# A transformer layer on eight cores: another order of first loads, background products placed by helper load, and diagonal masks multiplied by GpSimd

## What was changed

The first loads of x, wkv and weights get one fixed order, and the first statistics, normalizations and casts get planned times of their own; half of the wkv casts go to VectorE. Twelve instead of ten gate and up products stand ahead of K. In the attention stage the background is dealt out by an estimate of the helper engines' load for each pair. The mask goes from VectorE's list to GpSimd's, with the same operation. The stores of the last sixteen output tiles are issued by SyncE, and a residual is loaded 2.5 planned us later. A one-column `exp` runs first on ScalarE.

```diff
-NPRE = 10
+NPRE = 12
+FIRST_STAT = [9.0, 12.7, 16.3, 20.0, 33.0, 41.5, 53.5, 62.0]
+FIRST_NORM = [16.0, 20.0, 24.5, 28.5, 41.0, 49.5, 61.0, 69.5]
+FIRST_CAST = [28.2, 25.5, 28.9, 30.9, 34.5, 36.5, 43.0, 44.7,
+              48.3, 49.8, 55.0, 56.6, 63.3, 65.0, 68.5, 70.2]
+FIRST_LOADS = [("x", 0), ("x", 1), ("x", 2), ("x", 3), ("w", 0), ("wkvl", 0), ("wkvl", 1),
+               ("wkvl", 2), ("wkvl", 3), ("w", 1), ("x", 4), ("wkvl", 4), ("wkvl", 5), ("w", 2),
+               ("x", 5), ("wkvl", 6), ("wkvl", 7), ("w", 3), ("wkvl", 8), ("wkvl", 9), ("x", 6),
+               ("wkvl", 10), ("wkvl", 11), ("w", 4), ("x", 7), ("wkvl", 12), ("wkvl", 13),
+               ("w", 5), ("wkvl", 14), ("wkvl", 15), ("tab", 0)]
...
-        sk = 7.5 + 3.9 * tau if tau < 4 else max(nk - 13.0, before + 8.0)
+        sk = FIRST_STAT[tau] if tau < 8 else max(nk - 13.0, before + 8.0)
...
-        p.on(p.sp, 13.0 + 1.8 * i, "wkvl", i)
-        p.on(p.act, 33.0 + 2.0 * i, "wkvc", i)
+        p.on(p.act if i % 2 else p.dve, FIRST_CAST[i], "wkvc", i)
+    for k, load in enumerate(FIRST_LOADS):
+        p.on(p.sp, -10.0 + 0.01 * k, *load)
...
-                p.on(p.pool, p.t + 1.0, "rst", m)
+                p.on(p.sp if kind == "O" and q == 3 else p.pool, p.t + 1.0, "rst", m)
                 if m + 4 < len(RES):
-                    p.on(p.sp, p.t + 4.0, "res", m + 4)
+                    p.on(p.sp, p.t + 6.5, "res", m + 4)
...
+        def helper(n):
+
+            U, i = PAIRS[n]
+            t = 0.15 + 2.1 * (512 - pair_c0(n)) / 1000.0
+            if i >= 8 * q:
+                t += 0.46
+            if i == unit_pairs(U) - 1:
+                t += 4.6
+            return t
+
+        use = (sum(helper(n) for n in pairs) + 0.35 * total) / (att_total + total)
+
+        def share(n):
+
+            return max(0.05, helper(n) - use * 4 * (512 - pair_c0(n)) / 512 * MM)
...
             if i >= 8 * q:
-                p.on(p.dve, p.t + 1.4, "mask", n)
+                p.on(p.pool, p.t + 1.4, "mask", n)
...
-            att_done += dur
-            fill(b0 + (total - b0 - reserve) * att_done / att_total)
+            share_done += share(n) / 2
+            fill(b0 + (total - b0 - reserve) * share_done / share_total)
...
         def gpsimd_program(e):
...
+                elif kind == "mask":
+                    c0 = pair_c0(n)
+                    e.wait_ge(s_e, n + 1)
+                    v = pb3[n % 4][:, :, c0:c0 + 64]
+                    e.tensor_tensor(out=v, in0=v, in1=mask3[:, :, :],
+                                    op=ALU.mult).then_inc(s_m, 1)
...
         def scalar_program(e):
             e.wait_ge(s_ini, 2)
+            e.activation(out=warm[:], in_=n128[:], func=AF.Exp)
```

More of the change, by code:

```diff
@@ L168 @@
 RES += [("O", 3, _dt) for _dt in range(NDT)]
+NRST = len(RES) - NDT
 RES_AT = {it: m for m, it in enumerate(RES)}
@@ L210, in make_plan @@
     for tau in range(4):
-        p.t = 17.5 + 4.2 * tau
+        p.t = FIRST_NORM[tau] + 2.2
         transposes(tau)
+    p.t = 33.5
     gq = [(ht, up) for ht in range(NHT) for up in (0, 1)]
@@ L249, in make_plan @@
             p.on(p.sp, p.t - 24.0, "tab", r + 1)
-    p.on(p.sp, 41.0, "tab", 0)
     kv_end = p.t
@@ L255, in make_plan @@
         norm_key[tau] = max(T_end[tau] - 6.0, T_end[tau - 2] + 0.3 if tau >= 2 else 0.0)
-        if tau < 4:
-            norm_key[tau] = T_end[tau] - 1.5
+        if tau < 8:
+            norm_key[tau] = FIRST_NORM[tau]
     for tau in range(68):
@@ L264, in make_plan @@
         p.on(p.act, nk, "norm", tau)
-        p.on(p.sp, -10.0 + 0.1 * tau if tau < 4 else before + 0.2, "x", tau)
+        if tau >= 8:
+            p.on(p.sp, before + 0.2, "x", tau)
     for i in range(16):
-        p.on(p.sp, 13.0 + 1.8 * i, "wkvl", i)
-        p.on(p.act, 33.0 + 2.0 * i, "wkvc", i)
+        p.on(p.act if i % 2 else p.dve, FIRST_CAST[i], "wkvc", i)
+    for k, load in enumerate(FIRST_LOADS):
+        p.on(p.sp, -10.0 + 0.01 * k, *load)
     pend = []
@@ L380, in make_plan @@
         att_total = sum(4 * (512 - pair_c0(n)) / 512 for n in pairs) * MM
+        def helper(n):
[9 more added lines that the diff above has]
+            return max(0.05, helper(n) - use * 4 * (512 - pair_c0(n)) / 512 * MM)
+        share_total = sum(share(n) for n in pairs)
         reserve = 24.0
@@ L383, in make_plan @@
         more = True
-        bg_done, att_done = 0.0, 0.0
+        bg_done, share_done = 0.0, 0.0
         if q == 0:
@@ L442, in make_plan @@
     for n, it in enumerate(ITEMS):
-        cast[n] = max(used[n - 3] + 0.15, cast[n - 1] + 0.01) if n >= 3 else 21.5 + 2.0 * n
+        cast[n] = max(used[n - 3] + 0.15, cast[n - 1] + 0.01) if n >= 3 else (
+            28.3, 32.0, 40.6)[n]
         if not plain(n):
             p.on(p.dve, cast[n], "cA", n)
-            p.on(p.act, cast[n], "cB", n)
+            p.on(p.act, cast[n] + ((5.3, 7.0, 0.1)[n] if n < 3 else 0.0), "cB", n)
         if copied(n):
             p.on(p.pool, cast[n] + 2.0, "cp", n)
-        if n < 3:
-            p.on(p.sp, -5.0 + 0.1 * n, "w", n)
-        elif plain(n):
+        if n < 6:
+            continue
+        if plain(n):
             p.on(p.sp, cast[n], "w", n)
@@ L521, in build_program @@
     n128 = put("n128", [128, 1], F32, 4)
+    warm = put("warm", [128, 1], F32, 4)
     ccol = [put(f"ccol{i}", [128, 16], F32, 64) for i in range(2)]
@@ L630, in build_program @@
         s_wkl = [sem(f"wkv_ld{i}") for i in range(4)]
-        s_wkc = sem("wkv_cast")
+        s_wkc = [sem("wkv_cast_dve"), sem("wkv_cast_act")]
         s_tab = sem("ktab_ld")
@@ L663, in build_program @@
         s_rst = [sem(f"res_store{i}") for i in range(4)]
+        s_fst = [sem(f"last_store{i}") for i in range(4)]
         s_xnl = sem("xnT_ld")
@@ L785, in sync_program @@
                     if n >= 4:
-                        e.wait_ge(s_wkc, n - 3)
+                        e.wait_ge(s_wkc[n % 2], n // 2 - 1)
                     e.dma_start(out=wkvf[n % 4][:], in_=wkv_in[n * 128:(n + 1) * 128, :]
@@ L833, in sync_program @@
                     rk, q, dt = RES[n]
-                    if n >= 4:
+                    if n - 4 >= NRST:
+                        e.wait_ge(s_fst[n % 4], 16 * ((n - 4 - NRST) // 4 + 1))
+                    elif n >= 4:
                         e.wait_ge(s_rst[n % 4], 16 * (n // 4))
@@ L847, in sync_program @@
                                 ).then_inc(s_rl[n % 4], 16)
+                elif kind == "rst":
+                    rk, q, dt = RES[n]
+                    e.wait_ge(s_rev, n + 1)
+                    e.dma_start(out=outT[dt * 128:(dt + 1) * 128, q * 512:(q + 1) * 512],
+                                in_=res[n % 4][:]).then_inc(s_fst[n % 4], 16)
                 elif kind == "kv":
@@ L866, in sync_program @@
             for i in range(4):
-                e.wait_ge(s_rst[i], 16 * (len(RES) // 4))
+                e.wait_ge(s_rst[i], 16 * (NRST // 4))
+                e.wait_ge(s_fst[i], 16 * ((len(RES) - NRST) // 4))
         def gpsimd_program(e):
@@ L971, in vector_program @@
                                     op1=ALU.add).then_inc(s_y0, 1)
+                elif kind == "wkvc":
+                    e.wait_ge(s_wkl[n % 4], 16 * (n // 4 + 1))
+                    e.tensor_copy(out=wkv3[:, n, :], in_=wkvf[n % 4][:]).then_inc(s_wkc[0], 1)
                 elif kind == "rope":
@@ L1033, in vector_program @@
                     if n == 20:
-                        e.wait_ge(s_wkc, 16)
+                        e.wait_ge(s_wkc[0], 8)
+                        e.wait_ge(s_wkc[1], 8)
                     if n == 36:
@@ L1120, in vector_program @@
                     e.tensor_copy(out=ccol[n % 2][:], in_=BK[job[2]][:, 0:16]).then_inc(s_c2, 1)
[L1121 to L1126, removed]
                 elif kind == "acc":
@@ L1232, in scalar_program @@
                     e.wait_ge(s_wkl[n % 4], 16 * (n // 4 + 1))
-                    e.copy(out=wkv3[:, n, :], in_=wkvf[n % 4][:]).then_inc(s_wkc, 1)
+                    e.copy(out=wkv3[:, n, :], in_=wkvf[n % 4][:]).then_inc(s_wkc[1], 1)
                 elif kind == "kev":
@@ L1329, in tensor_program @@
                         if r == 0 and g == 0:
-                            e.wait_ge(s_wkc, dt + 1)
+                            e.wait_ge(s_wkc[dt % 2], dt // 2 + 1)
                         kmm = e.matmul(out=BK[use % 2], lhsT=wkv3[:, dt, g * 128:(g + 1) * 128],
```

## The computation

```python
xn = layernorm(x)                                   # x: 2 x 8192 x 2048
q = rope(xn @ Wq + bq); k = rope(xn @ Wk + bk); v = xn @ Wv + bv   # 16 query heads, 4 KV heads, 128 wide
scores = q @ k.T / sqrt(128) + causal_bias
attn = softmax(scores) @ v @ Wo + bo
gate = silu(xn @ dequant(wq_gate).T); up = xn @ dequant(wq_up).T   # 5632 wide, 8-bit weights
x = x + attn + (gate * up) @ dequant(wq_down).T
```

## Baseline

| | |
|---|---|
| three runs, us | 4074.5, 4183.37, 4601.53 |
| profiled execution, us | 4074.11 |
| span of its slowest core, us | 4072.6 |
| spans of all cores, us | 4045.4 to 4072.6 |
| TensorE busy | 3829.7 us (94%) |
| VectorE busy | 2848.3 us (70%) |
| ScalarE busy | 2304.9 us (57%) |
| GpSimd busy | 433.1 us (11%) |
| diagonal mask on VectorE, 128x128 bf16, x512 | median 220 ns |
| GpSimd copy of 128x2048 bf16 | mean 2016 ns |
| GpSimd tensor-scalar of 128x1 f32 (Newton step) | mean 408 ns |
| VectorE idle before `acc` (L1147), until its mask | 107.0 us, 431 times |

### Profiler output for the unedited kernel

One profiled execution on the slowest core, in us unless ns is written; L12 is line 12 of the kernel. 1 busy time (PEld: TensorE's weight loads), 2 busy tenths in 40 slices (PEclk: granted clock), 3 DMA queues, 4 the chain that ended last, 5 costly groups with the idle time before them and its releaser, 6 DMA issues.

```text
span 4072.6 us, 73222 instructions; the slowest of 8 cores (4045.4 to 4072.6 us)
## 1 busy us (share of the span) xinstructions
PE 3829.7 (94%) x20108; PEld 1794.0 (44%) x20108; DVE 2848.3 (70%) x4381; ACT 2304.9 (57%) x2269; POOL 433.1 (11%) x812
## 2 busy tenths in 40 slices
PE   4999999999888999999999999999999999999997
PEld 2444444444434444444444444444444444444443
DVE  3666666646776666666767777777768888888871
ACT  5555555534443555555545666666546677776760
POOL 2344445400000100000000000000000000000001
PEclk9999999999999999999999999999999999999999
DMA  7444544365444863335445533344455533333546
GB/s 242 151 140 148 173 162 165 132 214 183 131 121 149 285 196 98 100 92 160 148 151 178 154 103 109 103 129 142 138 146 170 176 109 111 113 108 105 148 129 170
DMA packets 210693, 598.74 MB, mean 147 GB/s; under 512 B 24960, under 2 KB 24960, under 8 KB 197120
## 3 DMA queue, kind: packets, MB, share of 16 engines
q1 hardware_dynamic: 188352, 520.64, 42.4%
q0 software_dynamic: 21952, 73.42, 5.0%
HBM read 520.56 MB, written 73.40 MB: 146 GB/s over the span
## 4 chain that ended last, share of the span: by engine, by line
PE 72%; DVE 9%; issue 8%; ACT 4%; DMA 4%; POOL 2%; DVEq 1%; SPq 0%; ACTq 0%; POOLq 0%
PE P L1370 24%; PE P L1401 13%; PE P L1462 9%; PE P L1481 9%; PE P L1417 4%; PE P L1385 4%; PE P L1331 4%; PE P L1340 4%; ACT pb L1293 1%; DVE acc L1144 1%; PE P L1313 1%; DVE st L957 1%; DVE pb L1125 1%; POOL yb L878 1%; DMA kt_scr<-kout 1%
## 5 line engine op out<-in xcount | busy, mean ns | idle before, releaser
L1370 PE MATMUL P<-xnT,wbf 128*128 128x512 bf16 x5632 | 1397.9, 381 | 44.4 <-DVE feat L1187 22.1
L1293 ACT ACTIVATE pb<-P,ccol 128x1024 bf16<-128x1024 f32 x832 | 918.0, 1110 | 568.0 <-PE P L1462 526.3
L1144 DVE TENSOR_TENSOR acc<-acc,pb 128x1024 f32<-128x1024 f32 x720 | 881.2, 1224 | 315.3 <-ACT pb L1293 266.3
L1370 PEld LDWEIGHTS P<-xnT,wbf 128*128 128x128 bf16 x5632 | 535.1, 98 | 668.6 <-issue 86.2
L1401 PE MATMUL P<-guT,wbf 128*128 128x512 bf16 x2816 | 706.2, 384 | 10.2 <-DVE guT L1039 3.7
L1481 PE MATMUL P<-pb,kvb 128*128 128x512 bf16 (+14 forms) x2560 | 660.7, 340 | 49.1 <-DVE pb L1125 45.7
L1462 PE MATMUL P<-qT,kvb 128*128 128x512 bf16 (+7 forms) x2560 | 671.2, 344 | 8.6 <-ACT pb L1296 4.6
L1256 ACT ACTIVATE wbf<-raw,n 128x2048 bf16<-128x2048 uint8 (+1 forms) x304 | 538.8, 1774 | 239.6 <-PE P L1370 110.0
L1296 ACT ACTIVATE pb<-P,ccol 128x896 bf16<-128x896 f32 (+6 forms) x448 | 299.9, 683 | 295.7 <-PE P L1462 230.1
L1401 PEld LDWEIGHTS P<-guT,wbf 128*128 128x128 bf16 x2816 | 265.6, 98 | 304.9 <-issue 24.2
L1147 DVE TENSOR_TENSOR acc<-acc,pb 128x896 f32<-128x896 f32 (+6 forms) x448 | 310.1, 692 | 110.0 <-DVE pb L1125 107.0
(11 more groups left out here) (103 smaller groups left out, 2809.1 us busy)
## 6 DMA issues: line engine op xcount, KB each, us to landing
raw<-wgu SPq DMA_DIRECT2D x176, 512.0 KB, 4.3
kvb<-kt_scr SPq DMA_DIRECT2D x320, 256.0 KB, 3.3
kvb<-v_scr SPq DMA_DIRECT2D x320, 256.0 KB, 3.9
xb<-x_perm SPq DMA_DIRECT2D x64, 1024.0 KB, 5.7
raw<-wd SPq DMA_DIRECT2D x128, 352.0 KB, 3.9
wbf<-wq_scr SPq DMA_DIRECT2D x48, 512.0 KB, 4.6
wbf<-wo_scr SPq DMA_DIRECT2D x48, 512.0 KB, 5.7
raw<-wq_t SPq DMA_DIRECT2D x16, 1024.0 KB, 8.5
```

What stands on the lines that cost most here:

```text
L1144: e.tensor_tensor(out=acc[:], in0=acc[:], in1=pb[n % 4][:], op=ALU.add).then_inc(s_acc, 1)
L1293: e.activation(out=pb[n % 4][:], in_=SB[n % 2], func=AF.Exp, scale=EXPS, bias=ccol[q % 2][:, h:h + 1]).then_inc(s_e, 1)
L1370: gmm = e.matmul(out=BK[b], lhsT=wbf[it % 3][:, wo_ + dt * 128:wo_ + (dt + 1) * 128], rhs=xnT3[:, dt, :], start=(dt == 0), stop=(dt == 15))
```

## Expected

The prediction took TensorE, busy 94% of the span, to bound the kernel. It summed 27 (start) + 47 (attention waits) + 8 (clock) + 2 (last stores) = 84 us, from 4074 to 3990 us, range 3950 to 4042.

## Measured

Faster: a run takes 0.61% less time than it did.

The changed kernel takes 4051.3 us (median) against 4078.7 us before. The ratio is 0.9939, with a 95% interval of 0.9919 to 0.9958: about 25 us faster, where 84 us were forecast.

What follows compares the result with a forecast made beforehand.

Steps and rivals of the forecast that it cites:

- the 55 us that the prediction had for them: Attention stage: 47 us of TensorE's waits and 8 us of clock were to be won.
- TensorE bounds the kernel: Whole kernel: TensorE is busy 94% of the span, so only 243 us idle and reduced-clock stretches can be won.
- the mask's move pays, and that a lag of two pairs hides its time on GpSimd: Attention stage: TensorE waits 46 us for masks; on GpSimd a mask takes 0.3 to 0.5 us, covered by the lag.
- VectorE's own wait between mask and sum, 107 us: Attention stage, 128x896 group: masks on GpSimd end this wait, 107 us over 431 pairs.
- now goes where the helpers are loaded: Attention stage: background products placed where helpers are loaded; no size of its own, within 47 us waits and 8 us clock.
- 47 us of waits and 8 us of clock: Attention stage: won from TensorE's waits for masks (46 us), turned reciprocals (18), features (22), and from its 0.91 clock.
- the eighth x tile lands near 66 us: Start: about 17.8 MB up to this tile at 279 GB/s land near 66 us, against 95.5 before.
- K then starts at 92 us: Start: first K product near 92 us instead of 112.6, after load waits for casts and twelve products of 3.45 us.
- The 20 us for the earlier transfers: Start: K starting earlier gives 20 us; the tile's full 29 us was not counted.
- the 7 us for two more products ahead of K: Start: two more products done before K give 7 us, making 27 us in all there.
- the last stores by SyncE give 2 us: End of the kernel: issuing the last stores from SyncE gives 2 us.
- The way to the other side: Attention stage: GpSimd's stores and copies delay every second of 512 masks, holding TensorE 0.6 us each: 4145 us; no separate chance.

## Review

### Why the prediction was wrong

The forecast was 84 us; 25 us came. The main cause is one part of the change that was booked as a gain and was a loss: the new dealing of background products. With the mask on GpSimd and the new loads, it lengthens the attention stages (from the first to the last attention product, mean over the cores of one execution) by 14.5 us, from 2937.1 to 2951.6. That comes from its 4.6 us term for the last pair of each unit: with this term alone taken out the stages take 2914.5 us and the kernel 4011 us instead of 4051. The stages are then 53.2 us shorter than before, near the 55 us that the prediction had for them; as they were changed, 16.1 us came. In core means the 24.8 us are: 7.4 us won ahead of the attention by the loads; in the attention stages 33.4 us won by the mask, 14.5 us lost by the dealing and 2.8 us lost with the new loads (a difference of the size of the cores' own scatter); and 1.3 us won behind them. Some 3.5 us of the 7.4 and of the 14.5 are only work that the new dealing moves from ahead of the first attention product to behind it.

- **That TensorE bounds the kernel, and only its idle time and low clock can be won:** right. It was 94% busy before and after.
- **That the mask's move pays, and that a lag of two pairs hides its time on GpSimd:** the gain was right, the hiding only half. Alone on the kernel before, the move shortened the attention stages by 33.4 us; TensorE's waits for masks fell from 45.9 to 13.0 us, its idle time in all by 22.5 us. But leaving the masks out altogether shortens the stages by 29.3 us more. The mask took 0.427 us in the median, within the 0.3 to 0.5 us forecast, but up to 1.48 us beside one of VectorE's sums.
- **That it ends VectorE's own wait between mask and sum, 107 us:** wrong. With the mask moved alone the sums waited 227 us for masks, against 121.6 us before (107.0 of them in the group that the prediction names), as a sum now waits for another engine whose mask it slows.
- **That the background "now goes where the helpers are loaded", counted as help within 47 us of waits and 8 us of clock:** this step failed, and it is the dearest. I read the formula's aim and did not count what it does to each pair. In quarters 1 to 3 it puts 9.5 to 13.4 pieces (of four matmuls each) behind a unit's last scores, where 0.1 to 0.5 stood, and halves what stands beside the first pairs. ScalarE's exp of 1.11 us then sets the pace of some of them, and the wait of scores for exp rises from 4.1 us to 19.0 us in quarters 1 to 3 (11.0 us with the mask moved alone). In quarter 0 TensorE waits 13.2 us for the split reciprocals (1.1 before) and 13.1 us for features (7.1). Of the 47 us of waits, TensorE's idle time gave 11.2. Dealing by helper load is not wrong in itself: without the term it is 22.6 us better than the old dealing.
- **That the eighth x tile lands near 66 us instead of 95.5:** right, in part by luck: it landed at 64.3 to 67.6 us on the eight cores, but the transfers ran at 314 GB/s from 25 to 50 us and at 196 from 50 to 75, not at an even 279.
- **That K then starts at 92 us, which with the two products done before it gives 27 us:** wrong. K starts at 109.2 us against 109.3 before, 43 us behind the tile and not 26. The 20 us for the earlier transfers did not come; of the 7 us for two more products ahead of K 4 to 6 came (with the old dealing put back, and so the same work ahead of it, the first attention product started at 975.7 us on four cores, against 979.5 on the same four before and 981.3 on all). I counted the loads up to the tile and not those behind it that K needs as well: the sixth weight item, for the added products, was asked for only at 79.5 us on the slowest core, as SyncE's ordered queue waited 46 us of the first 120 us for wkv casts, about the 50 us of before. Six buffers for these pieces in place of four brought K to 100.8 us and attention 7.7 us earlier, which shows the wait as a cause. The rest, with a wait for x buffers that grew from 22.7 to 53.6 us and the planned places of the last tiles' statistics and normalizations, was not tried.
- **That the last stores by SyncE give 2 us:** the end after the last projection shrank by 2.0 us; no run took this part alone, nor the one-column `exp` or the later residual load.
- **The way to the other side, stores and copies holding the masks on GpSimd:** it did not come. TensorE waited 3.1 us for masks from 984 to 4000 us in the changed kernel.

Two parts that each shorten the same waits don't add. At the new dealing the mask's move is worth 13.5 us (2965.1 to 2951.6), at the old one 33.4 us. With the mask on VectorE the new loads and dealing together leave the attention stages 2.6 us shorter. It may be that the heap of pieces also gave VectorE time to catch up with its masks, and that once these were gone only its cost was left. That reading fits the waits (with the mask on VectorE, the new loads and dealing take the mask waits from 45.9 to 21.3 us and those for exp from 5.8 to 20.1 us) and was not tested apart. What the mask on GpSimd would cost with sums that don't read two SBUF tensors was not tried either.

### What to carry to other kernels

Count what a new schedule puts between two neighbouring steps before you book a gain for it: a term that is right as a load (4.6 us of helper work at a unit's end) is wrong as a place, if the helper can do that work beside the next steps. When a change has several parts that attack the same wait, time each alone and each pair; here one part beat the whole (4033.9 and 4042.5 us with the mask moved alone, against 4049.8 to 4051.9). For the start of a kernel, follow every load, cast and statistic that the first dependent product needs, and the buffer waits ahead of each in an ordered queue: here the one tile that was followed landed at 67 us as bytes over bandwidth said, and the product still started at 109.

### What the runs showed of the hardware

- A 128x128 bf16 multiplication on GpSimd took 0.41 to 0.44 us with VectorE quiet (VectorE: 0.22 us), up to 1.48 us beside VectorE's sum of two SBUF tensors, and up to 1.06 us beside a weight cast on VectorE alone (kernel with the mask moved alone).
- VectorE's sums of 128x896 took at most 1.09 us before, and at most 1.31 us with the mask moved alone and 1.47 us in the changed kernel; of the sums of diagonal pairs on core 7, 41 and 46 ran more than 0.06 us over the median of their size (none before), and every one of these had a mask on GpSimd beside it. The hold-up works both ways.
- Cores with the same work differed by 16 to 37 us of some 4000 within one profiled execution, at granted clocks of 0.987 to 0.994, and which core is slowest changes. In the attention stages alone they differed by 7 to 16 us.
